# GpSimd's product of the states with C: two operations over two blocks each in place of one over four

## The chip, the cores and the metric

The kernel runs on the 8 cores of one Trainium2 chip as one launch. Each core computes the whole first layer and a share of the second, and no core sends anything to another. The metric is the device time in microseconds of the slowest core.

## The reference, cut to what matters

Two adaLN layers over 1024 tokens of width 256. Layer 0's mixer is a state space scan: 512 channels with 16 states each, and every state is a recurrence over all tokens.

```
dA = jnp.exp(dt[..., None] * A)
dBu = (dt * h)[..., None] * Bp[:, :, None, :]

def step(s, xs):
    dA_t, dBu_t = xs
    s = s * dA_t + dBu_t
    return (s, s)
...
y = jnp.einsum('lben,bln->ble', states, Cp)
y = y + h * D
y = y * jax.nn.silu(gate)
return jnp.einsum('ble,he->blh', y, out_proj_w)
```

The change touches the factor `Cp` of the einsum: each state's values, over all channels and tokens, are multiplied by that state's row of C, and the 16 products are then added.

## The kernel before, in words

The tokens are cut into two halves of 512, early and late. A **step** k is one state number of one half: steps 0 to 15 are the 16 states of the early half, steps 16 to 31 those of the late half. A step has four **blocks** j = 0 to 3 of 128 channels, so a block is 128 partitions by 512 tokens, and the 128 blocks of the program are counted by i = 4k + j. Five queues work on them:

- ScalarE (ACT) makes a block's decays (`decay`, L1289) into a ring of 8 blocks, which a scan frees, and a step's inputs times B (`times_b`, L1300) into two buffers, which TensorE frees.
- TensorE (PE) transposes the inputs of a block into one of three PSUM banks (`input_term`, L723). Block i waits until scan i - 3 is done.
- VectorE (DVE) runs the scan of a block (`scan`, L1758), one instruction, and leaves 512 states per partition in `st_ring`, which holds four steps.
- GpSimd (POOL) multiplies a step's four blocks by the row of C, in place (`times_c`, L1556, one instruction over 128x2048). In the early half it first copies the last column of each block into `carry` (L1553), since the product overwrites it and the late half's scan starts from it. The product waits for the copy's own semaphore. The last two steps are multiplied block by block (`last_times_c`, L1563), and the very last block by VectorE (L1799). After steps 2 to 5 GpSimd has one more product each (`scaled_input`, L1517).
- TensorE adds the products up (`add_state`, L747), by a transpose of each block into four PSUM banks, and VectorE can then scan into that place of the ring again.
- SyncE (SP) loads a row of C on all partitions (`spread_c`, L492) into a ring of four, when the product four steps back is done.

TensorE's order is written out by hand. The function `sums_until` (L767 to L772) says how many blocks are to be added after input block i: up to i = 66 those up to block i - 13, then two more for each input, so that all 64 early blocks are in the banks after input 71; the late half goes on with block i - 13 behind input i, and the last adds follow input 127. The early sums have to be there because VectorE takes them out, gated, in the middle of its scans (`y_out`, L1772): behind scans 70, 71, 72 and 73, and the first of these waits for all 64 sums. Behind inputs 73, 74, 76 and 77 TensorE fills the same four banks with the skip term of the late half, once each has been taken out.

After the last add VectorE takes out the late half's sums, and the output projection, layernorm and the rest of the two layers follow.

The lines that wait for GpSimd's counters: L745 (TensorE, `cmul_done`), L491 (SyncE, `cmul_done`), L1756 (VectorE, `carry_ready`).

Of the kernel before, what the change touches and what calls it, by code (L numbers as in the profile page):

```python
# [15 lines left out]
P = 128  # L16
# [4 lines left out]
HT = 512  # L21
RING = 4
# [3 lines left out]
EC = E // P  # L26
NS = 16
# [35 lines left out]
ALU = mybir.AluOpType  # L63
# [7 lines left out]
def adaln_two_layers(nc, d, out):  # L71
    ctx = ExitStack()
    with ctx:
# [37 lines left out]
        carry = sbt(ctx, "carry", [P, NS, EC])  # L111
# [45 lines left out]
        with ExitStack() as during:  # L157
# [4 lines left out]
            cbc = sbt(during, "cbc", [P, RING, HT])  # L162
# [98 lines left out]
        STEPS = NH * NS  # L261
# [13 lines left out]
        def over(ap, shape):  # L275
            return ap.broadcast_to(shape)
# [74 lines left out]
            "dbu_mm": "PE: dt * h * B of a block in PSUM",  # L351
            "dA_ready": "Act: exp(dt * A) of a block",
            "scan_done": "DVE: states of a block",
            "carry_ready": "Pool: a step's last states of the early half",
            "cmul_done": "Pool: a step's states times C; of the last step each block but the last",
            "cmul_last": "DVE: the last step's last block times C",
            "sum_done": "PE: a block of them added up in PSUM",
            "gate_silu": "Act: tanh of half of a chunk of the gate",
# [90 lines left out]
        s = {name: sem(name) for name in signals}  # L449

        block = ctx.enter_context(nc.Block())

        @block.sync
        def _(sp):
# [31 lines left out]
            def spread_c(k):  # L486
                th, n = k // NS, k % NS
                if n == 0:
                    sp.wait_ge(s["c_stored"], 16 * (th + 1))
                if k >= RING:  # L490
                    sp.wait_ge(s["cmul_done"], k - RING + 1)  # L491
                sp.dma_start(cbc[:, k % RING, :], over(c_rows[n:n + 1, th * HT:(th + 1) * HT], [P, HT]))\  # L492
                    .then_inc(s[f"c_row{k % RING}"], 16)

# [39 lines left out]
        def _(pe):  # L534
# [45 lines left out]
            for n in range(2 * KC):  # L580
                last = mod_column(7, [wcol0[:, k, :] for k in range(KC)], n, 0, n)
# [94 lines left out]
            for c in range(HC):  # L676
                last = nc.tensor.transpose(ps[:, 6, c * P:(c + 1) * P], dtt[:, c, :], ident[:])
# [62 lines left out]
            def add_state(i):  # L740
                k, j = i // EC, i % EC
                if i == TILES - 1:
                    pe.wait_ge(s["cmul_last"], 1)
                else:
                    pe.wait_ge(s["cmul_done"], k + 1 + (j if k == STEPS - 1 else 0))  # L745
                for c in range(HC):
                    last = mm(ps[:, c, j * P:(j + 1) * P], st_ring[:, k % RING, j, c * P:(c + 1) * P], ident[:],  # L747
                              start=False, stop=k % NS == NS - 1 and j == EC - 1, is_transpose=True)
                last.then_inc(s["sum_done"], 1)
# [25 lines left out]
            for i in range(TILES):  # L775
# [14 lines left out]
                if LATE_BC <= i < LATE_BC + EC:  # L790
                    j = i - LATE_BC
                    if j == 0:
                        pe.wait_ge(s["uT_sb"], EC)
                    last = bc_by_tokens(1, j, 7)
# [4 lines left out]
                if COLUMNS <= i < COLUMNS + 6 * KC:  # L799
                    n = i - COLUMNS  # L800
# [3 lines left out]
                    last = mod_column(7, [w[:, n // 4] for w in wcol2], n % 4, int(n >= 2 * KC), n)  # L804
                    if n == 6 * KC - 1:
                        last.then_inc(s["mod_mm"], 1)
                if i in LATE_U:
                    j = LATE_U.index(i)
# [76 lines left out]
            for c in range(HC, TC):  # L885
                last = router_and_ranks(c, 0, E0)
# [5 lines left out]
            for c in range(HC, TC):  # L892
                last = router_and_ranks(c, E0, E0 + P)
# [48 lines left out]
            for c in range(HC):  # L942
                last = square_sum(c)
# [6 lines left out]
            for c in range(HC, TC):  # L950
                last = square_sum(c)
# [516 lines left out]
        def _(pool):  # L1468
            tt = nc.gpsimd.tensor_tensor
            ts = nc.gpsimd.tensor_scalar  # L1470
            step = [0]
# [75 lines left out]


            def times_c(k):
                pool.wait_ge(s["scan_done"], EC * (k + 1))  # L1550
                states = st_ring[:, k % RING]
                if k < NS:
                    nc.gpsimd.tensor_copy(carry[:, k, :], states[:, :, HT - 1]).then_inc(s["carry_ready"], 1)  # L1553
                    pool.wait_ge(s["carry_ready"], k + 1)
                pool.wait_ge(s[f"c_row{k % RING}"], 16 * (k // RING + 1))
                tt(states, states, over(cbc[:, k % RING, :].unsqueeze(1), [P, EC, HT]), ALU.mult).then_inc(s["cmul_done"], 1)  # L1556

            def last_times_c(k, blocks):
                pool.wait_ge(s[f"c_row{k % RING}"], 16 * (k // RING + 1))
                for j in range(blocks):  # L1560
                    pool.wait_ge(s["scan_done"], EC * k + j + 1)
                    states = st_ring[:, k % RING, j, :]
                    last = tt(states, states, cbc[:, k % RING, :], ALU.mult)  # L1563
                    if k == STEPS - 1 or j == EC - 1:
                        last.then_inc(s["cmul_done"], 1)

            for k in range(STEPS):
# [36 lines left out]
        def _(dve):  # L1604
# [141 lines left out]
            def scan(i):  # L1746
                k, j = i // EC, i % EC
                th, n = k // NS, k % NS
                r = k % RING
                dve.wait_ge(s["dA_ready"], i + 1)  # L1750
                dve.wait_ge(s["dbu_mm"], i + 1)
                if k >= RING:
                    dve.wait_ge(s["sum_done"], i - RING * EC + 1)
                first = 0.0
                if th:
                    dve.wait_ge(s["carry_ready"], n + 1)  # L1756
                    first = carry[:, n, j:j + 1]
                V.tensor_tensor_scan(st_ring[:, r, j, :], dA_ring[:, i % (2 * EC), :], ps[:, 4 + i % 3, :], first,  # L1758
                                     ALU.mult, ALU.add).then_inc(s["scan_done"], 1)
# [438 lines left out]
```

## Time and profile before

| | us |
|---|---|
| median of 3 runs | 363.3 (362.92 to 363.36) |
| the profiled execution's own time | 363.01 |
| its span, first to last instruction of the slowest core (core 3) | 361.0 |
| spans of the 8 cores | 356.4 to 361.0 |
| PE busy | 328.9 (91%) |
| DVE busy | 270.7 (75%) |
| ACT busy | 236.4 (65%) |
| POOL busy | 183.8 (51%) |

The profile is one execution, and its rows are those of core 3. 2.0 us of the execution's time lie outside the span. A timeline row gives the start, the duration, engine, line, operation and operands; xN means that N instructions stand in one row, and the duration is then from the first one's start to the last one's end. In brackets stands the idle time before it, and what ended it.

### The profile page before, as it was taken

To read this page: it belongs to the slowest core of one execution; us is meant where nothing else is said; L and a number is where in the kernel's file an instruction comes from. 1 tells how busy PE (TensorE), PEld (TensorE's weight loads), DVE (VectorE), ACT (ScalarE), POOL (GpSimd) and SP (SyncE) were. 2 spreads that over 40 slices of the span, in tenths; PEclk is the share of its full clock that TensorE was granted. 3 is DMA by queue.
4 is the path that set the end of the run, shared out by engine and by line. 5 is a ranking of instruction groups with operands and counts; after the bars stand their busy time and mean duration, and the time that the engine had idled before them with its cause. 6 is when DMAs were issued, how large, how long until landed. Compare 5 with 4: busy or idle time off the path is not lost.

```text
span 361.0 us, 5890 instructions; the slowest of 8 cores (356.4 to 361.0 us)
## 1 busy us (share of the span) xinstructions
PE 328.9 (91%) x2235; PEld 260.6 (72%) x2235; DVE 270.7 (75%) x439; ACT 236.4 (65%) x392; POOL 183.8 (51%) x102
## 2 busy tenths in 40 slices
PE   8899999999989899898799999799879969999795
PEld 3546469988778688796699998687657535677684
DVE  0598469999999999999869799544488558633674
ACT  3684778999999999989959996133155533033321
POOL 1131492999999999799759789400000003000133
PEclk9999999999999999999969999999899977999999
DMA  5806005112021221621551110008994000000000
GB/s 88 280 3 176 1 0 120 46 45 61 29 60 58 63 56 35 232 60 29 127 106 31 59 31 0 2 4 243 331 336 161 0 1 0 2 0 0 2 2 15
DMA packets 11115, 26.11 MB, mean 72 GB/s; under 512 B 2608, under 2 KB 3248, under 8 KB 10320
## 3 DMA queue, kind: packets, MB, share of 16 engines
q1 hardware_dynamic: 10944, 25.72, 24.8%
q8 instruction: 17, 0.28, 0.3%
q14 instruction: 10, 0.08, 0.1%
q10 hardware_dynamic: 144, 0.03, 0.0%
HBM read 25.55 MB, written 0.20 MB: 71 GB/s over the span
## 4 chain that ended last, share of the span: by engine, by line
PE 57%; ACT 19%; DVE 12%; issue 5%; POOL 3%; DMA 3%; SPq 0%; POOLq 0%; DVEq 0%; ACTq 0%
ACT sw L1300 7%; ACT dA_ring L1289 7%; PE ps L723 7%; PE ps L747 7%; DVE st_ring L1758 4%; PE ps L921 4%; PE ps L591 3%; PE ps L762 3%; DMA wcol<-in_wcol_dram 3%; POOL st_ring L1563 2%; PE ps L873 2%; PE ps L721 2%; PE ps L1059 2%; PE ps L550 2%; PE ps L640 2%
## 5 line engine op out<-in xcount | busy, mean ns | idle before, releaser
L1556 POOL TENSOR_TENSOR st_ring<-st_ring,cbc 128x2048 f32<-128x2048 f32 x30 | 136.8, 4562 | 19.0 <-DVE st_ring L1758 14.1
L1300 ACT ACTIVATE sw<-uT,bct 128x512 f32<-128x512 f32 x120 | 85.3, 711 | 9.3 <-PE ps L723 7.5
L1289 ACT ACTIVATE dA_ring<-dt_,aneg 128x512 f32<-128x512 f32 x128 | 90.3, 710 | 0.0
L1758 DVE TENSOR_TENSOR_SCAN st_ring<-dA_ring,carry,ps 128x512 f32<-128x512 f32 x64 | 78.4, 1268 | 7.7 <-PE ps L723 4.0
L723 PE MATMUL ps<-ident,sw 128*128 128x128 f32 x480 | 74.6, 279 | 7.8 <-DVE st_ring L1758 4.8
L1758 DVE TENSOR_TENSOR_SCAN st_ring<-dA_ring,ps 128x512 f32<-128x512 f32 x64 | 74.5, 1206 | 4.2 <-ACT dA_ring L1289 2.4
L747 PE MATMUL ps<-ident,st_ring 128*128 128x128 f32 x512 | 75.5, 277 | 1.1 <-POOL st_ring L1563 1.1
L747 PEld LDWEIGHTS ps<-ident,st_ring 128*128 128x128 f32 x512 | 61.3, 145 | 6.2 <-issue 4.2
L723 PEld LDWEIGHTS ps<-ident,sw 128*128 128x128 f32 x480 | 56.0, 144 | 13.4 <-ACT sw L1300 7.8
L1592 POOL TENSOR_TENSOR ks<-kk,wkt 128x512 f32<-128x512 f32 x2 | 2.6, 1321 | 57.3 <-ACT wkt L1426 57.3
L1601 POOL TENSOR_TENSOR g<-hT,g 128x512 f16<-128x512 f32 (+2 forms) x7 | 7.4, 1054 | 47.4 <-DVE g L2089 47.4
L545 PE MATMUL ps<-zero 128*128 128x512 bf16 x78 | 20.8, 414 | 1.5 <-POOL eps L1482 1.5
L1711 DVE SCALAR_TENSOR_TENSOR hc<-ps,small,hc 128x511 f32<-128x511 f32 (+2 forms) x24 | 17.7, 746 | 1.2 <-POOL hc L1508 0.7
L545 PEld LDWEIGHTS ps<-zero 128*128 128x128 bf16 x78 | 8.1, 106 | 10.8 <-issue 3.1
L598 PE MATMUL ps<-wmix,hT 128*128 128x512 f32 x32 | 15.4, 602 | 0.0
L591 PE MATMUL ps<-hT,wmix 128*128 128x512 f32 x32 | 14.7, 598 | 0.6 <-DVE hT L1668 0.4
L762 PE MATMUL ps<-wo,hc 128*128 128x256 f32 x64 | 15.1, 382 | 0.1
L1621 DVE BATCH_NORM_STATS2 st<-x 128x6 f32<-128x256 f32 x24 | 8.5, 414 | 8.6 <-DMA x<-in_x_dram 8.4
L1088 PE MATMUL ps<-h,w 128*128 128x128 f16 x200 | 12.8, 219 | 0.4
L1465 ACT ACTIVATE hT<-ps 128x512 f32<-128x512 f32 (+2 forms) x7 | 3.8, 551 | 13.9 <-PE ps L1107 13.8
L762 PEld LDWEIGHTS ps<-wo,hc 128*128 128x128 f32 x64 | 11.6, 190 | 1.7 <-issue 0.3
L921 PE MATMUL ps<-wkvif,hT 128*128 128x400 f32 x32 | 11.9, 509 | 1.0 <-ACT hT L1370 1.0
(330 smaller groups left out, 505.8 us busy)
## 6 DMA issues: line engine op xcount, KB each, us to landing
cbc<-c_rows SPq DMA_DIRECT2D x32, 256.0 KB, 3.4
w<-in_w_dram SPq DMA_DIRECT2D x3, 1600.0 KB, 22.7
wmix<-in_win_dram SPq DMA_DIRECT2D x2, 512.0 KB, 7.9
wg<-in_wg_dram SPq DMA_DIRECT2D x1, 1024.0 KB, 9.8
wu<-in_wu_dram SPq DMA_DIRECT2D x1, 1024.0 KB, 12.8
wd<-in_wd_dram SPq DMA_DIRECT2D x1, 1024.0 KB, 15.3
dt_<-in_wcol_dram SPq DMA_DIRECT2D x1, 768.0 KB, 7.6
uT<-in_wcol_dram SPq DMA_DIRECT2D x1, 768.0 KB, 9.1
```

Source lines behind the costliest of these rows:

```text
L545: mm(ps[:, b, :], zero16[:, 0:P], zero16[:, :], start=alone, stop=alone)
L591: last = mm(ps[:, b, :], win[:, k, j * P:(j + 1) * P], hT[:, k, th * HT:(th + 1) * HT], start=k == 0, stop=k == KC - 1)
L598: last = mm(ps[:, b, :], hT[:, k, c * P:(c + 1) * P], win[:, k, E:], start=k == 0, stop=k == KC - 1)
L723: last = nc.tensor.transpose(dst, sw[:, k % 2, c, j * P:(j + 1) * P], ident[:])
L747: last = mm(ps[:, c, j * P:(j + 1) * P], st_ring[:, k % RING, j, c * P:(c + 1) * P], ident[:], start=False, stop=k % NS == NS - 1 and j == ...
L762: last = mm(ps[:, b, (c % 2) * D:(c % 2 + 1) * D], hc[:, j, c * P:(c + 1) * P], wo0[:, j, :], start=j == 0, stop=j == EC - 1)
L921: last = mm(ps[:, b, 0:n], h[:, k], w[:, k, :], start=k == 0, stop=k == KC - 1)
L1289: A(dA_ring[:, i % (2 * EC), :], dt_[:, j, half(th)], ACT.Exp, scale=aneg[:, n, j:j + 1])\
L1300: ins = A(sw[:, k % 2, c, :], uT[:, th * HC + c, :], ACT.Copy, scale=bct[:, th * HC + c, n:n + 1])
L1556: tt(states, states, over(cbc[:, k % RING, :].unsqueeze(1), [P, EC, HT]), ALU.mult).then_inc(s["cmul_done"], 1)
L1711: last = V.scalar_tensor_tensor(out_, ps[:, b, 0:HT - n], small0[:, j, k:k + 1], out_, ALU.mult, ALU.add)
L1758: V.tensor_tensor_scan(st_ring[:, r, j, :], dA_ring[:, i % (2 * EC), :], ps[:, 4 + i % 3, :], first, ALU.mult, ALU.add).then_inc(s["scan_d ...
```

## The change

Of every step but the last two, GpSimd multiplies blocks 0 and 1 as soon as scan 4k + 1 is done, and blocks 2 and 3 after scan 4k + 3. In the early half each product has a copy of its two last columns ahead of it. The semaphores `carry_ready` and `cmul_done` count halves of a step, and who waits for them waits for the half that it needs. The copy of a step's first two blocks now stands behind the wait for the row of C.

```diff
@@ SyncE, spread_c
                 if k >= RING:
-                    sp.wait_ge(s["cmul_done"], k - RING + 1)
+                    sp.wait_ge(s["cmul_done"], 2 * (k - RING + 1))
@@ TensorE, add_state
-                    pe.wait_ge(s["cmul_done"], k + 1 + (j if k == STEPS - 1 else 0))
+                    pe.wait_ge(s["cmul_done"], 2 * k + 1 + (j if k == STEPS - 1 else j // 2))
@@ GpSimd
             def times_c(k):
-                pool.wait_ge(s["scan_done"], EC * (k + 1))
                 states = st_ring[:, k % RING]
-                if k < NS:
-                    nc.gpsimd.tensor_copy(carry[:, k, :], states[:, :, HT - 1]).then_inc(s["carry_ready"], 1)
-                    pool.wait_ge(s["carry_ready"], k + 1)
                 pool.wait_ge(s[f"c_row{k % RING}"], 16 * (k // RING + 1))
-                tt(states, states, over(cbc[:, k % RING, :].unsqueeze(1), [P, EC, HT]), ALU.mult).then_inc(s["cmul_done"], 1)
+                for j in (0, 2):
+                    pair = states[:, j:j + 2, :]
+                    pool.wait_ge(s["scan_done"], EC * k + j + 2)
+                    if k < NS:
+                        nc.gpsimd.tensor_copy(carry[:, k, j:j + 2], pair[:, :, HT - 1]).then_inc(s["carry_ready"], 1)
+                        pool.wait_ge(s["carry_ready"], 2 * k + j // 2 + 1)
+                    tt(pair, pair, over(cbc[:, k % RING, :].unsqueeze(1), [P, 2, HT]), ALU.mult).then_inc(s["cmul_done"], 1)
@@ GpSimd, last_times_c
-                    if k == STEPS - 1 or j == EC - 1:
+                    if k == STEPS - 1 or j % 2:
                         last.then_inc(s["cmul_done"], 1)
@@ VectorE, scan
-                    dve.wait_ge(s["carry_ready"], n + 1)
+                    dve.wait_ge(s["carry_ready"], 2 * n + j // 2 + 1)
```

GpSimd's queue in the early half, steps 1 and 2, with the names of the semaphores that a row waits for (`c_row1` is the row of C in the second place of its ring). Before:

```order
L1553 COPY carry<-st_ring 128x4 [waits scan_done]
L1556 TENSOR_TENSOR st_ring<-st_ring,cbc 128x2048 [waits c_row1,carry_ready]
L1553 COPY carry<-st_ring 128x4 [waits scan_done]
L1556 TENSOR_TENSOR st_ring<-st_ring,cbc 128x2048 [waits c_row2,carry_ready]
L1517 TENSOR_TENSOR u<-dt_,hc 128x512 [waits dt_ready,u_T]
```

Now:

```order
L1556 COPY carry<-st_ring 128x2 [waits scan_done,c_row1]
L1558 TENSOR_TENSOR st_ring<-st_ring,cbc 128x1024 [waits carry_ready]
L1556 COPY carry<-st_ring 128x2 [waits scan_done]
L1558 TENSOR_TENSOR st_ring<-st_ring,cbc 128x1024 [waits carry_ready]
L1556 COPY carry<-st_ring 128x2 [waits scan_done,c_row2]
L1558 TENSOR_TENSOR st_ring<-st_ring,cbc 128x1024 [waits carry_ready]
L1556 COPY carry<-st_ring 128x2 [waits scan_done]
L1558 TENSOR_TENSOR st_ring<-st_ring,cbc 128x1024 [waits carry_ready]
L1517 TENSOR_TENSOR u<-dt_,hc 128x512 [waits dt_ready,u_T]
```

A step of the early half has four instructions where it had two; the elements are the same.

GpSimd's queue where the scans end, steps 28 and 29, the two small operations behind them and steps 30 and 31. Before:

```order
L1556 TENSOR_TENSOR st_ring<-st_ring,cbc 128x2048 [waits c_row0,scan_done]
L1556 TENSOR_TENSOR st_ring<-st_ring,cbc 128x2048 [waits c_row1,scan_done]
L1577 TENSOR_SCALAR modc<-modc 128x2 [waits mod_raw]
L1579 TENSOR_SCALAR modc<-modc 128x2x2
L1563 TENSOR_TENSOR st_ring<-st_ring,cbc 128x512 [waits scan_done,c_row2]
L1563 TENSOR_TENSOR st_ring<-st_ring,cbc 128x512 [waits scan_done] x3
```

Now:

```order
L1558 TENSOR_TENSOR st_ring<-st_ring,cbc 128x1024 [waits scan_done,c_row0]
L1558 TENSOR_TENSOR st_ring<-st_ring,cbc 128x1024 [waits scan_done]
L1558 TENSOR_TENSOR st_ring<-st_ring,cbc 128x1024 [waits scan_done,c_row1]
L1558 TENSOR_TENSOR st_ring<-st_ring,cbc 128x1024 [waits scan_done]
L1579 TENSOR_SCALAR modc<-modc 128x2 [waits mod_raw]
L1581 TENSOR_SCALAR modc<-modc 128x2x2
L1565 TENSOR_TENSOR st_ring<-st_ring,cbc 128x512 [waits scan_done,c_row2]
L1565 TENSOR_TENSOR st_ring<-st_ring,cbc 128x512 [waits scan_done] x3
```

The late half has no copies: a step there has two instructions where it had one. The queues of TensorE, ScalarE, VectorE and SyncE hold the same instructions in the same order; only the values that they wait for are others.

## Rows read from the trace of the kernel before

**Rows 1.** The page: POOL's busy tenths in 40 equal slices of the span.
```profile
POOL 1131492999999999799759789400000003000133
```

**Rows 2.** Windows, early half: us; busy and count of PE, PEld, DVE, ACT, POOL; PEclk, DMA.
```profile
110.00:143.00 33.00, 30.88 (x239) 26.54 (x238) 32.74 (x33) 33.00 (x55) 32.52 (x14) 1.00 0.20 58
```

**Rows 3.** Timeline of POOL, from its last products ahead of the scans to step 2.
```profile
49.73 2.35 POOL L1541 TENSOR_TENSOR wo<-wo,gbc 128x1024 f32<-128x1024 f32 x1
52.04 1.28 POOL L1541 TENSOR_TENSOR wf<-wf,gbc 128x512 f32<-128x512 f32 x1
...
57.76 0.19 POOL L1553 COPY carry<-st_ring 128x4 f32<-128x4 f32 x1 [3.75 <-DVE st_ring L1758]
61.25 4.55 POOL L1556 TENSOR_TENSOR st_ring<-st_ring,cbc 128x2048 f32<-128x2048 f32 x1 [3.30 <-DMA cbc<-c_rows]
65.74 0.20 POOL L1553 COPY carry<-st_ring 128x4 f32<-128x4 f32 x1
66.01 4.55 POOL L1556 TENSOR_TENSOR st_ring<-st_ring,cbc 128x2048 f32<-128x2048 f32 x1
70.51 0.18 POOL L1553 COPY carry<-st_ring 128x4 f32<-128x4 f32 x1
```

**Rows 4.** Timeline of POOL, the products of steps 15 and 16.
```profile
137.79 9.11 POOL L1556 TENSOR_TENSOR st_ring<-st_ring,cbc 128x2048 f32<-128x2048 f32 x2
```

**Rows 5.** Timeline of PE: step 15's adds, blocks 0 and 1, then 2 and 3.
```profile
142.66 1.04 PE L747 MATMUL ps<-ident,st_ring 128*128 128x128 f32 x8
...
143.97 1.04 PE L747 MATMUL ps<-ident,st_ring 128*128 128x128 f32 x8
```

**Rows 6.** Timeline of DVE: the first early sum taken out.
```profile
145.12 0.69 DVE L1772 SCALAR_TENSOR_TENSOR gate<-ps,gate 128x512 f32<-128x512 f32 x1
```

**Rows 7.** Timeline of PE: an add of step 10, block 2, and the input behind it.
```profile
122.17 0.60 PE L747 MATMUL ps<-ident,st_ring 128*128 128x128 f32 x4
123.47 0.63 PE L723 MATMUL ps<-ident,sw 128*128 128x128 f32 x4 [0.71 <-DVE st_ring L1758]
```

**Rows 8.** Timeline of ACT: the last wait for PE among the decays.
```profile
155.91 0.72 ACT L1300 ACTIVATE sw<-uT,bct 128x512 f32<-128x512 f32 x1 [1.38 <-PE ps L723]
```

**Rows 9.** Timeline of DVE: a stretch of the late half in which it waits for ACT.
```profile
168.53 3.73 DVE L1758 TENSOR_TENSOR_SCAN st_ring<-dA_ring,carry,ps 128x512 f32<-128x512 f32 x3 [0.42 <-ACT dA_ring L1289]
```

**Rows 10.** Timeline of POOL, steps 28 and 29, then 30 and 31.
```profile
211.38 9.26 POOL L1556 TENSOR_TENSOR st_ring<-st_ring,cbc 128x2048 f32<-128x2048 f32 x2 [1.66 <-DVE st_ring L1758]
...
221.00 9.08 POOL L1563 TENSOR_TENSOR st_ring<-st_ring,cbc 128x512 f32<-128x512 f32 x7
```

**Rows 11.** The chain that ended last: start, us, what; step 29's last scan.
```profile
214.73 1.27 DVE st_ring L1758
```

**Rows 12.** Timeline of PE: the last 14 adds.
```profile
223.42 4.99 PE L747 MATMUL ps<-ident,st_ring 128*128 128x128 f32 x44
228.91 0.66 PE L747 MATMUL ps<-ident,st_ring 128*128 128x128 f32 x4 [0.50 <-POOL st_ring L1563]
230.13 1.09 PE L747 MATMUL ps<-ident,st_ring 128*128 128x128 f32 x8 [0.56 <-POOL st_ring L1563]
```

**Rows 13.** Timeline of DVE: the last block's product, and the late sums taken out.
```profile
226.49 1.24 DVE L1799 TENSOR_TENSOR st_ring<-st_ring,cbc 128x512 f32<-128x512 f32 x1
231.33 2.48 DVE L1772 SCALAR_TENSOR_TENSOR gate<-ps,gate 128x512 f32<-128x512 f32 x4 [3.60 <-PE ps L747]
```

**Rows 14.** Windows of core 3 (first two rows) and of core 5.
```profile
176.90:180.30 3.40, 1.55 (x15) 1.55 (x15) 2.99 (x3) 3.40 (x6) 2.02 (x2) 1.00 1.02 273
180.30:187.10 6.80, 6.80 (x34) 6.80 (x35) 3.84 (x3) 2.63 (x5) 4.21 (x1) 0.50 0.64 119
...
176.90:180.30 3.40, 1.74 (x17) 1.74 (x17) 2.79 (x3) 3.40 (x7) 2.02 (x2) 1.00 0.71 221
180.30:187.10 6.80, 6.80 (x66) 6.80 (x66) 6.56 (x6) 5.59 (x10) 5.72 (x2) 1.00 0.50 121
```

More of the change, by code:

```diff
@@ L353, in adaln_two_layers @@
             "scan_done": "DVE: states of a block",
-            "carry_ready": "Pool: a step's last states of the early half",
-            "cmul_done": "Pool: a step's states times C; of the last step each block but the last",
+            "carry_ready": "Pool: half of a step's last states of the early half",
+            "cmul_done": "Pool: half of a step's states times C; of the last step each block but the last",
             "cmul_last": "DVE: the last step's last block times C",
```

## The prediction

> **What bounds the kernel now.** I read the page's slices first, then the windows of the scans, then GpSimd's timeline, and last where TensorE and VectorE meet it. GpSimd is busy for half of the span only, but its slices show 9 tenths or more from the seventh to the sixteenth [rows 1], and in the window from 110 to 143 us it is busy 32.52 of 33.0 us, beside ScalarE with 33.00 and VectorE with 32.74 [rows 2]. So the early half of the scans has three saturated engines. ScalarE sets the pace there, and GpSimd runs behind it without a gap: a step is a copy and a product, and one starts where the other ends (65.74, 66.01, 70.51) [rows 3]. The reader is to see that GpSimd starts late, since its first product waits until 61.25 for the row of C, and has no idle time in which to make that good.
>
> Two places wait for it. The first is the seam between the halves: step 15's product starts at 137.79 and ends at 142.34 (two products take 9.11, the first of them 4.55 as at 61.25) [rows 3, 4]. TensorE adds that step's blocks 0 and 1 at 142.66 and its blocks 2 and 3 from 143.97 to 145.01 [rows 5], and VectorE takes the first early sum out at 145.12 [rows 6]. GpSimd is 0.3 us early for block 0 and 1.63 us early for block 2. That is all the slack there is. The second place is the end: step 29's last scan ends at 216.00 [rows 11], its product at 220.64, the last seven products run from 221.00 to 230.08 [rows 10], and TensorE's last adds wait 0.50 and 0.56 us for them and end at 231.22 [rows 12]. VectorE has idled 3.60 us by then [rows 13].
>
> **The early half: more work for a full engine.** The elements are the same; the instructions double. Three terms:
>
> 1. Each of 16 steps gets a second copy. From a copy's start to the start of its product is 0.27 us (65.74 to 66.01) [rows 3]; the copy of two columns instead of four is priced like that, as both are all fixed cost. +0.27 a step.
> 2. Each product becomes two. The 128x1024 product at 49.73 is followed 2.31 us later by the next, the 128x2048 product at 66.01 4.50 us later [rows 3]. 2 x 2.31 - 4.50 = +0.12 a step.
> 3. Step 0's copy ran at 57.76, while the row of C was awaited until 61.25 [rows 3]. Now it stands behind that wait: +0.27 once.
>
> So 16 x 0.39 + 0.27 = 6.5 us: GpSimd finishes step 15 at 142.34 + 6.51 = 148.85. Its waits can't absorb any of that, for it has none in the early half.
>
> The Trainium skill (GPSIMD Engine Reference, section 3.1) gives 4497 ns for a two-input product of 2048 elements at about 2.6 cycles each, at the 1.2 GHz of its specifications; an estimate from it is 4437 ns of elements and 60 ns for an instruction. By it term 2 is 0.06 and not 0.12, the delay below 4.0 us and the time 365.5. The row of 4.55 us agrees with its total, and the two starts decide the share.
>
> TensorE uses the first half of a step earlier than it could, and needs it less: what it needs at the seam is the second half. Block 2 of step 15 can be added from 148.88 on instead of 143.97: a delay of **4.9 us**. On the way there some adds are late too. A step takes GpSimd 4.77 now (65.74 to 70.51) [rows 3], so step 10 ends five steps ahead of step 15, at 142.34 - 5 x 4.77 = 118.5, and would end at 118.5 + 0.27 + 11 x 0.39 = 123.1, where TensorE adds its block 2 at 122.17. The input behind that add waits 0.71 us for a scan anyway [rows 7], and it covers this; without that cover the same lateness would only be paid earlier, since GpSimd's own chain fixes the end of step 15.
>
> Does the delay reach the end? Behind the late y_out on VectorE stand all the late scans; behind TensorE's late adds stand inputs 71 on; ScalarE can only run ahead by eight decays and two buffers of inputs. At 155.91 it already waits 1.38 us for TensorE [rows 8], so it is at that limit and shifts with the rest. From about 164 VectorE waits for ScalarE now and then (0.42) [rows 9], but ScalarE is late by then as well. I count nothing back. SyncE's rows of C for steps 16 to 19 and the large loads behind them start up to 6.5 us later, behind `cmul_done`; a row still goes out four steps ahead of its product, and the loads are first read at block 95, a whole half of the late scans later.
>
> **The late half and the end: a gain.** There GpSimd waits for scans, and a step costs only the 0.12 of term 2, in idle time. At the end the first product of step 29 runs beside its last two scans, so behind 216.1 only 2.31 us are left: 218.4 instead of 220.6. The two small operations (0.39) and the seven products (9.08) then end at 227.9 instead of 230.08 [rows 10]. TensorE no longer waits; it goes through its last 14 adds in one row. The 11 of rows 12 take 4.99, so (4.99 - 0.60) / 10 = 0.44 from one to the next, and 13 x 0.44 + 0.60 = 6.3: 223.42 to 229.74, against 231.22. The last block's product on VectorE is ready at 227.73 [rows 13], in time. TensorE is late next, and the gain is **1.5 us**, less than the 2.2 that GpSimd gains.
>
> **Sum.** 363.01 + 4.9 - 1.5 = **366.4 us**, against the profiled execution's 363.01; the median of the three runs, 363.3, is 0.3 above that, which I leave inside the range. Bounds: term 2 at nothing gives a delay of 0.03 + 17 x 0.27 - 1.63 = 3.0 and 364.5; products at their own recorded 2.35 instead of their spacing make it 0.20, the delay 6.2 and the time 367.7. I take 0.12 since it is the spacing that a full queue repeats.
>
> **Rivals.**
>
> *A. TensorE's clock falls in the new gap.* The last three halves before the seam would end at 143.7, 146.3 and 148.9 (2.58 apart, half of 4.77 + 0.39), each followed by two adds and an input, so TensorE would wait three times for 1 us or more. The trace shows such a dip: busy 1.55 of 3.4 us before 180.30, and the granted clock is then 0.50 (1.2 GHz) for 6.8 us. On core 5 the same dip (1.74 of 3.4) is followed by 1.00 [rows 14]. VectorE starts 3 instructions in that stretch on core 3 and 6 on core 5, so it costs two or three scans, about 3 us, where TensorE is full. Behind the seam VectorE sets the pace (scans and y_outs), so I price it at half: 366.4 + 1.5 = 367.9. Against it: a dip does not always bring it, and the slowest core already pays for one.
>
> *B. The surcharge is hidden, only the gain is left: faster.* Place: the start of step 15's product. The delay is 16 x surcharge - 1.33 us, so under 0.18 us a step it is below the gain of 1.5, and with all of it hidden the time is 361.5. For it: the recorded copy is under 0.2 us, and part of it may lie under the product ahead. Against it: the starts 65.74 and 66.01 already count that overlap, and the product waits for the copy.
>
> The Trainium skill (Perfetto Trace Analysis, section Optimizing Scalar/DVE Operations) says that instructions of an engine that isn't saturated but causes bubbles elsewhere may be broken up, so that work completes sooner. Taken for GpSimd as a whole, busy half of the span, it gives B's 361.5; taken by stages it holds for the end alone, and 32.52 of 33.0 speaks against it before the seam.
>
> *C. The change doesn't bring the early start at the end.* If the first product of step 29 can't start beside the scans (the row of C not there, or step 28 still running), the delay stands alone: 367.9. Against it: from step 18 on GpSimd waits for the scan each time, 1.66 us before step 28 [rows 10].
>
> *D. Little changes:* delay and gain within 0.7 us of each other, a surcharge of 0.14 to 0.22 a step. About 363.3.
>
> **Chances.** Forecast 0.68 (its own range 364.4 to 367.8), A 0.14, C 0.05, B 0.08, D 0.05. A measurement of this kernel can tell about 0.2%, 0.7 us, from no change. Faster by more 0.08, within 0.05, slower 0.87. The range leaves out B and D and the far ends of the costs: 364.0 to 369.0.
>
> **What would show it.** In the profile after: 60 products of 128x1024 with 2.31 us from start to start, and 32 copies; step 15's second product ending near 148.9; before the first y_out a wait of VectorE of about 4.9 us that was not there, and waits of TensorE's adds for GpSimd of 1 to 2 us from 141 to 149; ScalarE's waits for TensorE grown by as much; at the end an unbroken row of 14 adds. Step 15 ending before 145 would refute terms 1 and 2; ending near 149 with scans after 164 not later than before would refute the passage of the delay; a granted clock of 0.50 behind 148 is A.

## The result, and the profile after

| | before | after |
|---|---|---|
| median, us | 363.33 (362.92 to 364.00) | 368.81 (368.06 to 368.99, 4 runs) |
| ratio, 95% interval | | 1.0144 [1.0118, 1.0170] |
| profiled execution, its span | 363.01, 361.0 (core 3) | 368.66, 366.3 (core 7) |
| spans of the 8 cores | 356.4 to 361.0 | 361.0 to 366.3 |

The change makes the kernel slower by 5.5 us; 366.4 was forecast, and the range reached to 369.0. In some executions the cores of one die run at a lower granted clock throughout and the time is some per cent longer; ratios, intervals and mean spans here leave these out. The rows of after are those of core 7. Its `times_c` has the copy in L1556 and the product in L1558; the scan is L1760 and y_out L1774.

The page's slices, and the window of the early scans; they answer to [rows 1, 2].

```profile
POOL 1130674999999999999959889200000002000033
```
```profile
110.00:143.00 33.00, 30.22 (x221) 24.53 (x220) 32.51 (x32) 32.98 (x55) 31.96 (x27) 1.00 0.18 50
```

GpSimd is as full as before, and its unbroken run of nines is longer, slices 8 to 20 where it was 8 to 16 (the prediction let it begin at the seventh, which is a 2): it does the same elements for longer. Its timeline shows the first steps, as [rows 3]:

```profile
59.92 0.19 POOL L1556 COPY carry<-st_ring 128x2 f32<-128x2 f32 x1 [6.73 <-DMA cbc<-c_rows]
60.19 2.36 POOL L1558 TENSOR_TENSOR st_ring<-st_ring,cbc 128x1024 f32<-128x1024 f32 x1
62.49 0.18 POOL L1556 COPY carry<-st_ring 128x2 f32<-128x2 f32 x1
...
65.33 2.36 POOL L1558 TENSOR_TENSOR st_ring<-st_ring,cbc 128x1024 f32<-128x1024 f32 x1
67.63 0.19 POOL L1556 COPY carry<-st_ring 128x2 f32<-128x2 f32 x1
...
70.48 2.37 POOL L1558 TENSOR_TENSOR st_ring<-st_ring,cbc 128x1024 f32<-128x1024 f32 x1
...
144.90 0.20 POOL L1556 COPY carry<-st_ring 128x2 f32<-128x2 f32 x1
145.18 11.68 POOL L1558 TENSOR_TENSOR st_ring<-st_ring,cbc 128x1024 f32<-128x1024 f32 x5
```

The first copy waits for the row of C and is 0.27 us ahead of its product. A step takes 70.48 - 65.33 = 5.15 us, where it took 4.77. The product at 145.18 is the last of step 15. TensorE and VectorE at the seam, as [rows 5, 6]:

```profile
142.46 1.09 PE L747 MATMUL ps<-ident,st_ring 128*128 128x128 f32 x8 [1.05 <-POOL st_ring L1558]
...
145.03 1.09 PE L747 MATMUL ps<-ident,st_ring 128*128 128x128 f32 x8 [1.04 <-POOL st_ring L1558]
145.95 0.60 PE L723 MATMUL ps<-ident,sw 128*128 128x128 f32 x4
147.59 1.09 PE L747 MATMUL ps<-ident,st_ring 128*128 128x128 f32 x8 [1.03 <-POOL st_ring L1558]
148.52 1.04 PE L723 MATMUL ps<-ident,sw 128*128 128x128 f32 x8
```
```profile
144.08 1.28 DVE L1760 TENSOR_TENSOR_SCAN st_ring<-dA_ring,carry,ps 128x512 f32<-128x512 f32 x1 [0.73 <-ACT dA_ring L1289]
148.79 0.69 DVE L1774 SCALAR_TENSOR_TENSOR gate<-ps,gate 128x512 f32<-128x512 f32 x1 [3.43 <-PE ps L747]
```

The last three pairs of adds ahead of the take-out each wait about 1 us for a product; the pair before them waits 0.16 us. Between two of them stands one input and then nothing, until GpSimd ends it. VectorE has idled 3.43 us when the first early sum can be taken out. ScalarE's timeline there and behind it, as [rows 8]:

```profile
146.59 0.72 ACT L1300 ACTIVATE sw<-uT,bct 128x512 f32<-128x512 f32 x1 [2.64 <-PE ps L723]
...
153.18 0.72 ACT L1300 ACTIVATE sw<-uT,bct 128x512 f32<-128x512 f32 x1 [1.56 <-PE ps L723]
...
159.58 0.72 ACT L1300 ACTIVATE sw<-uT,bct 128x512 f32<-128x512 f32 x1 [1.37 <-PE ps L723]
```

Its waits for TensorE make 5.6 us from 130 to 170 us, where they made 1.5 before: 4.0 us more, so the engine that sets the pace is held too.

The seam on all cores, from the timelines, each time counted from the end of scan 0 of its core:

| core | 0 | 1 | 2 | 3 | 4 | 5 | 6 | 7 |
|---|---|---|---|---|---|---|---|---|
| before: first product starts | 7.66 | 7.69 | 4.85 | 7.48 | 4.85 | 7.65 | 7.93 | 7.83 |
| before: first take-out | 91.37 | 91.39 | 91.36 | 91.35 | 91.35 | 91.37 | 91.61 | 91.54 |
| after: first product starts | 6.84 | 8.28 | 5.99 | 7.83 | 6.51 | 8.02 | 7.85 | 7.23 |
| after: first take-out | 95.42 | 96.86 | 94.56 | 96.40 | 95.06 | 96.57 | 96.45 | 95.83 |

Before, the take-out comes at 91.4 to 91.6 whether the row of C lands early or late. After, it comes 88.58 us behind the first product on every core, to 0.03 us: GpSimd's chain from the landing of its first row of C now fixes it, and each core is late by as much as its row is. On average that is 4.5 us, on core 3 5.0, on core 7 4.5. The lateness of scan 91 against core 5 of before is the same as that of the take-out within 0.05 us on every core (core 7: 4.48), so nothing is won back there. On cores 1 and 4, whose clock doesn't fall between the seam and the last scan, that scan is still 5.49 and 3.68 us late, as scan 88 was (5.49 and 3.69): the delay passes to the end in full.

The end, in the timelines of POOL, PE and DVE, as [rows 10, 12, 13]:

```profile
215.09 7.13 POOL L1558 TENSOR_TENSOR st_ring<-st_ring,cbc 128x1024 f32<-128x1024 f32 x3 [0.63 <-DVE st_ring L1760]
...
222.59 8.65 POOL L1565 TENSOR_TENSOR st_ring<-st_ring,cbc 128x512 f32<-128x512 f32 x7
```
```profile
227.13 6.28 PE L747 MATMUL ps<-ident,st_ring 128*128 128x128 f32 x56
```
```profile
230.20 1.58 DVE L1801 TENSOR_TENSOR st_ring<-st_ring,cbc 128x512 f32<-128x512 f32 x1
233.51 2.48 DVE L1774 SCALAR_TENSOR_TENSOR gate<-ps,gate 128x512 f32<-128x512 f32 x4 [1.73 <-PE ps L747]
```

The last 14 adds run in one row of 6.28 us. From the last scan to the last add is 1.53 to 1.57 us less than before on each of the 8 cores.

A delay of 4.5 us and a gain of 1.55 explain 3 of the 5.5 us. Most of the rest lies behind the adds: 366.3 - 233.4 = 132.9 us on core 7, against 361.0 - 231.2 = 129.8 on core 3 before. Windows of that stage, first of core 3 before, then of core 7 after (columns as in [rows 2]):

```profile
293.00:299.80 6.80, 6.58 (x16) 3.37 (x16) 3.88 (x13) 0.16 (x1) 0.00 (x0) 0.50 0.00 1
299.80:303.20 3.40, 3.08 (x8) 1.08 (x8) 3.37 (x7) 0.31 (x2) 2.73 (x3) 1.00 0.00 0
303.20:306.60 3.40, 3.40 (x10) 2.54 (x9) 3.27 (x6) 2.51 (x3) 0.00 (x0) 0.50 0.00 0
```
```profile
295.60:312.70 17.10, 16.77 (x34) 8.66 (x35) 11.28 (x23) 3.02 (x5) 2.72 (x3) 0.50 0.00 0
```

TensorE's granted clock is 0.50 (1.2 GHz) for 10.2 of 13.6 us before, and for 17.1 us without a break after. It isn't core 7 alone: in these two executions the time behind the last add is 129.3 us before and 131.5 after in the mean over the 8 cores.

### The profile page after: what moved, and what is told of

It reads as the page before. It is cut to its first block, busy times and chain, and to the rows that moved or that the text cites. A ratio compares the mean times of both kernels' runs of the same rounds, so it can differ in the third digit from the quotient of the medians.

```text
span 366.3 us, 5936 instructions; the slowest of 8 cores (361.0 to 366.3 us)
## 1 busy us (share of the span) xinstructions
PE 332.9 (91%) x2235; PEld 261.7 (71%) x2235; DVE 272.0 (74%) x439; ACT 237.2 (65%) x392; POOL 190.2 (52%) x148
## 4 chain that ended last, share of the span: by engine, by line
PE 58%; POOL 17%; ACT 11%; DVE 8%; issue 5%; POOLq 0%; DVEq 0%; ACTq 0%
POOL st_ring L1558 14%; PE ps L747 7%; PE ps L723 6%; PE ps L762 4%; ACT sw L1300 4%; ACT dA_ring L1289 4%; PE ps L921 3%; PE ps L591 3%; PE ps L545 3%; PE ps L873 2%; PE ps L721 2%; PE ps L1059 2%; PE ps L640 2%; PE ps L550 2%; PE ps L1014 2%
## 5 line engine op out<-in xcount | busy, mean ns | idle before, releaser
L1558 POOL TENSOR_TENSOR st_ring<-st_ring,cbc 128x1024 f32<-128x1024 f32 x60 | 141.6, 2378 | 11.5 <-DVE st_ring L1760 8.6
L1760 DVE TENSOR_TENSOR_SCAN st_ring<-dA_ring,carry,ps 128x512 f32<-128x512 f32 x64 | 78.5, 1269 | 8.7 <-ACT dA_ring L1289 3.4
L723 PE MATMUL ps<-ident,sw 128*128 128x128 f32 x480 | 74.7, 280 | 7.0 <-DVE st_ring L1760 4.0
L1760 DVE TENSOR_TENSOR_SCAN st_ring<-dA_ring,ps 128x512 f32<-128x512 f32 x64 | 74.5, 1206 | 4.3 <-ACT dA_ring L1289 2.5
L723 PEld LDWEIGHTS ps<-ident,sw 128*128 128x128 f32 x480 | 56.0, 144 | 12.6 <-ACT sw L1300 6.5
```

Of the source, the lines that this page charges most:

```text
L723: last = nc.tensor.transpose(dst, sw[:, k % 2, c, j * P:(j + 1) * P], ident[:])
L1558: tt(pair, pair, over(cbc[:, k % RING, :].unsqueeze(1), [P, 2, HT]), ALU.mult).then_inc(s["cmul_done"], 1)
```

## The experiments

The **theory**: GpSimd's early half is a chain without slack, so its surcharge adds up (a second copy 0.27 a step, a second product 0.12) and the last step's second half reaches the seam late, where TensorE and VectorE are held; the late half's split gives 1.5 us back. Rivals: the seam's clock fall; a price that lies in one of the two parts alone; a wait of VectorE's take-out alone.

Twelve runs of eleven kernels were made, on four chips, in groups that share the runs of the kernel before on their chip. "Span" is the mean over all cores and the executions that the ratio uses (4 to 12 of each run), and "half clock" is 2 x (1 - mean granted clock) x span, the time at 1.2 GHz that would lose a core's TensorE as much clock (in the first four runs' profiles stretches of 11 to 15 us at a granted clock of 0.81 are in it), both as the difference to the kernel before in the same group. "Seam" is the lateness of scan 88 in the profiled execution, against core 5 of before; "chain" runs from the first product's start to step 15's end (81.12 us before, where the row lands late).

| kernel | ratio [95%] | span | half clock | chain | seam, 8 cores |
|---|---|---|---|---|---|
| early_pairs | 1.0144 [1.0059, 1.0229] | +4.6 | +0.9 | 87.33 | 2.28 to 4.95 |
| late_pairs | 0.9972 [0.9929, 1.0015] | -0.9 | +1.7 | as before | -0.02 to 0.36 |
| one_copy_two_products | 1.0013 [0.9994, 1.0032] | +0.4 | +0.1 | 83.38 | -0.01 to 1.44 |
| two_copies_one_product | 1.0106 [1.0034, 1.0178] | +3.5 | +1.0 | 84.90 | 0.96 to 5.41 |
| change_again | 1.0111 [1.0077, 1.0145] | +3.8 | +2.7 | 87.33 | 4.80 to 5.29 |
| late_pairs_again | 0.9990 [0.9959, 1.0021] | -0.4 | +2.1 | as before | -0.02 to 0.06 |
| pairs_to_7 | 1.0099 [1.0060, 1.0138] | +3.2 | +5.7 | | 0.45 to 3.19 |
| after_takeout_later | 1.0127 [1.0100, 1.0155] | +3.7 | +3.2 | 87.34 | 1.81 to 5.43 |
| change_sums_later_2 | 1.0046 [1.0017, 1.0075] | +0.8 | +2.2 | 87.37 | -0.73 to 2.13 |
| change_sums_later_3 | 1.0031 [0.9998, 1.0064] | +0.3 | +2.9 | 87.37 | -0.52 to 1.71 |
| before_sums_later_3 | 0.9987 [0.9967, 1.0006] | -1.0 | -0.8 | 81.1 | -0.53 to -0.47 |
| late_pairs_sums_later_3 | 0.9975 [0.9950, 1.0000] | -1.3 | +1.4 | as before | -0.52 to -0.49 |

change_again is the changed kernel once more. Its seam is read from six cores, since on cores 4 and 5 the granted clock was 0.81 through most of the scans. Expected were 3.1 us more of mean span and no more than 1.5 us more at half clock; the rival, a clock that falls more often behind the seam, wanted 4.5 or more and 3 or more. The run lies between them, with 3.8 and 2.7.

### The two halves alone

`early_pairs` and `late_pairs` split the products of one half of the tokens and leave the other half as before; the counters follow.

```diff
+        def in_pairs(k):
+            return k < NS          # early_pairs; late_pairs: k >= NS
+        def products_until(k):
+            return k + sum(in_pairs(n) for n in range(k))
```

> Pairs in steps 0 to 15 only. Theory: the whole delay at the seam (4.7 us in the mean over the cores) and no gain at the end, so 1.5 us more than the full change: 370.3, with the last adds waiting for GpSimd twice as before. Rival (the gain at the end is made by fewer waits after a late seam, not by the pairs): same as the full change, 368.8.

> Pairs in steps 16 to 29 only; the early half has one copy and one product a step as before. Theory (GpSimd's early chain sets the seam, pairs at the end let it finish beside the scans): no delay at the seam, first early sum taken out 91.4 us after scan 0's end as before, an unbroken row of 14 last adds, and 1.5 us less than before: 361.8. Rival (smaller GpSimd instructions cost the other engines something wherever they stand): 363 to 364. Rival (part of the 5.5 us of the change comes from pairs in the late half): over 364.

The early half alone has the loss at the seam, and the row of adds at the end is broken as before, in the trace. The time doesn't separate it from the full change: the ratio is 1.0144 here and 1.0144 there, where 370.3 against 363.3 would be 1.019, and the interval holds both. PE of core 0:

```profile
225.84 5.00 PE L755 MATMUL ps<-ident,st_ring 128*128 128x128 f32 x44
231.34 0.66 PE L755 MATMUL ps<-ident,st_ring 128*128 128x128 f32 x4 [0.50 <-POOL st_ring L1586]
232.56 1.09 PE L755 MATMUL ps<-ident,st_ring 128*128 128x128 f32 x8 [0.57 <-POOL st_ring L1586]
```

The late half alone is late at the seam by 0.36 us at most, and has the whole gain at the end (core 0):

```profile
225.66 6.28 PE L755 MATMUL ps<-ident,st_ring 128*128 128x128 f32 x56
```

From the last scan to the last add is 1.53 to 1.57 us less than before on every core. So both parts are where the theory puts them. But the gain doesn't arrive in full: mean spans fall by 0.9 us here and by 0.4 in the repeat, and neither ratio is distinguishable from no change. The two runs have 1.7 and 2.1 us more at half clock.

> Pairs in the late half only, again, for a narrower interval. Theory: mean span of a core 1.5 us below before, ratio 0.996, interval under 1. Rival (no gain that can be measured): interval around 1.

That expectation failed: the ratio is 0.9990, its interval lies around 1, and the rival has it.

### The two parts of the surcharge

```diff
# one_copy_two_products, early half; late half as before
+                    nc.gpsimd.tensor_copy(carry[:, k, :], states[:, :, HT - 1])
+                for j, blocks in ((0, 2), (2, 2)): product
# two_copies_one_product, early half; late half as before
+                    for j in (0, 2):
+                        nc.gpsimd.tensor_copy(carry[:, k, j:j + 2], states[:, j:j + 2, HT - 1])
+                tt(states, states, ...)
```

> Early half: one copy of all four columns after the fourth scan, then two products of two blocks; late half as before. Only the split of the product is left. Theory: GpSimd's chain from its first product to the end of step 15 grows by 16 x 0.12 = 1.9 us, slack 1.6, so a delay of 0.3 and 363.6. Rival (an instruction's split costs most of the surcharge, the copy little): chain longer by 4 us or more, 366.

> Early half: two copies of two columns, each waited for, then one product of four blocks; late half as before. Only the second copy is left. Theory: chain longer by 15 x 0.27 = 4.05 us (step 0's copies run while the row of C is awaited), so a delay of 2.4 and 365.8. Rival (a copy lies under the product ahead of it): chain longer by under 1.5 us, no delay, 363.3. Rival (the late seam makes TensorE's clock fall somewhere later): the time is above 366.5 while the delay at the seam is 2.4.

POOL's timeline of the first, then of the second:

```profile
60.71 4.68 POOL L1565 TENSOR_TENSOR st_ring<-st_ring,cbc 128x1024 f32<-128x1024 f32 x2 [1.31 <-DMA cbc<-c_rows]
65.32 0.20 POOL L1559 COPY carry<-st_ring 128x4 f32<-128x4 f32 x1
65.61 4.69 POOL L1565 TENSOR_TENSOR st_ring<-st_ring,cbc 128x1024 f32<-128x1024 f32 x2
```
```profile
64.81 0.42 POOL L1560 COPY carry<-st_ring 128x2 f32<-128x2 f32 x2
65.32 4.55 POOL L1563 TENSOR_TENSOR st_ring<-st_ring,cbc 128x2048 f32<-128x2048 f32 x1
69.89 0.43 POOL L1560 COPY carry<-st_ring 128x2 f32<-128x2 f32 x2
```

A split product lengthens the chain by (83.38 - 81.12) / 16 = 0.14 us, a second copy by (84.90 - 81.12) / 15 = 0.25 (the first step's copies lie ahead of the first product). The two add up to 87.15, and the change has 87.33. The small copies are the dearer part, nearly two thirds of the surcharge with next to no elements.

Both expectations of the delay were too small on the cores whose row lands late: 0.9 to 1.4 us against 0.3, and 3.7 to 3.9 against 2.4. The slack of 1.6 us was read on core 3, for a step's second half. Behind a whole product all four adds are still to come, 2.56 us from step 15's end to the take-out; behind a half two are, 1.25 us. Five cores of the kernel before (0, 1, 5, 6, 7) have 2.56 or 2.57 there already: on them the slack for a second half is 1.3 us, and for a whole product there is none.

On two cores of two_copies_one_product the prediction's rival A can be seen. TensorE waits 2.16 us for step 15's product, and its clock falls at 148.9 us on core 3 and at 149.6 on core 4:

```profile
149.60:153.00 3.40, 3.40 (x18) 3.40 (x17) 0.28 (x1) 2.05 (x4) 3.40 (x1) 0.50 0.37 58
```

The first take-out comes 88.9 us behind the first product on these two, where the other cores have 87.5: 1.4 us, close to the 1.5 that the rival was priced at.

### How much of the chain is enough

`pairs_to_7` splits the early steps 0 to 7 and all late ones.

> Pairs in steps 0 to 7 and in the late half; steps 8 to 15 whole. Theory (the chain is a sum over steps): GpSimd's chain grows by 8 x 0.39 + 0.25 = 3.2 us or, by the runs so far, 0.2 + 8 x 0.39; the end of step 15 is then followed by four adds (2.56 us) and not two (1.25), so the delay at the seam is 3.2 less 0 to 1 for cores with an early row: 2.5 in the mean, mean span +1.0. Rival (only the last steps before the seam matter, an early lag is made good): no delay.

The first take-out comes 86.8 us behind the first product, where the change has 88.58. Eight steps of surcharge less are 3.1 us, and 1.3 us go the other way, since behind a whole product all four adds are still to come (2.57 us from step 15's end to the take-out, against 1.25). So the chain adds up over the steps, and it doesn't matter that these splits end 40 us ahead of the seam: on average it is 2.1 us late, against 4.5. The time lies above that share, 3.2 us on the mean span where 1.0 was expected, with 5.7 us more at half clock.

### Where the lateness enters

`after_takeout_later` keeps the change, and moves VectorE's take-outs and the skip terms behind them four blocks back. TensorE's sums stay where they are.

```diff
-EARLY_GATED = 70, 71, 72, 73
-LATE_SKIP = 73, 74, 76, 77
+EARLY_GATED = 74, 75, 76, 77
+LATE_SKIP = 77, 78, 79, 80
```

> The full change, and VectorE takes the early sums out four blocks later (behind scans 74 to 77, the late skip terms behind inputs 77 to 80). Theory (the cost is all in the meeting at the seam): four scans, 4.7 us, are moved into the wait, so the first take-out comes about 96.1 us after scan 0's end without a wait of VectorE for more than 1 us; a bubble of about 1 us where the late sums start; mean span about 0.5 us below before, 363 on a chip where before is 363.3. Rival (GpSimd's longer chain holds the ring of states or TensorE's queue up elsewhere too): as slow as the full change.

**My theory of the seam failed here.** The time didn't come back: 1.0127, and where the row lands late the seam is 4.4 to 4.6 us late (5.4 on core 6, whose clock falls at 154.2). By the change's 88.58 us it would be 4.9 to 5.0, so four blocks gave back some 0.5 us. PE and DVE of core 5:

```profile
145.88 1.09 PE L747 MATMUL ps<-ident,st_ring 128*128 128x128 f32 x8 [1.04 <-POOL st_ring L1558]
146.81 0.60 PE L723 MATMUL ps<-ident,sw 128*128 128x128 f32 x4
148.45 1.09 PE L747 MATMUL ps<-ident,st_ring 128*128 128x128 f32 x8 [1.04 <-POOL st_ring L1558]
```
```profile
147.50 1.28 DVE L1760 TENSOR_TENSOR_SCAN st_ring<-dA_ring,carry,ps 128x512 f32<-128x512 f32 x1 [1.29 <-PE ps L723]
150.07 3.62 DVE L1760 TENSOR_TENSOR_SCAN st_ring<-dA_ring,carry,ps 128x512 f32<-128x512 f32 x3 [1.28 <-ACT dA_ring L1289]
153.61 0.67 DVE L1774 SCALAR_TENSOR_TENSOR gate<-ps,gate 128x512 f32<-128x512 f32 x1
```

No wait stands ahead of y_out any more, and VectorE is late all the same: its scans now wait for TensorE's inputs (L723), which stand behind adds that wait for GpSimd, and for ScalarE, which has waited 2.64 us for the same inputs. VectorE's 3.43 us in the profile after were only the last of two holds. So the next kernels move both, TensorE's sums and the take-outs, by three or two blocks.

```diff
-        FIRST_SUM, LAG, HURRY = 16, 13, 39
+        FIRST_SUM, LAG, HURRY = 16, 13, 42
-EARLY_GATED = 70, 71, 72, 73
-LATE_SKIP = 73, 74, 76, 77
+EARLY_GATED = 73, 74, 75, 76
+LATE_SKIP = 76, 77, 78, 79
```

> The change as it is, with TensorE's hurry through the early sums (all 64 in after input 74 instead of 71), VectorE's four takings-out (behind scans 73 to 76) and the skip terms (behind inputs 76 to 79) all three blocks later. Three blocks are about 4.1 us at that place. Theory: the delay enters at the seam through both queues together, TensorE's adds in order and the take-out, and moving the take-out alone left TensorE's half of it. So the lateness behind the seam (4.0 to 5.3 us on most cores) should fall to 0 to 1.2, the 1.5 us at the end stays, and the ratio to the kernel before goes from 1.011 to 1.014 down to 0.997 to 1.003. Rival: what is late is carried on by the ring of four steps, since the late sums can only begin behind the skip terms; then scan 80, which needs the first of them, is still 2 us or more late, and the ratio stays at 1.006 or more.

> The same with two blocks instead of three (all 64 sums in after input 73, takings-out behind scans 72 to 75, skip terms behind inputs 75 to 78), about 2.8 us. Theory: lateness behind the seam 1.2 to 2.5 us, ratio 1.002 to 1.007. Rival of the ring: as with three blocks, 1.006 or more.

> Control: the same three blocks later in the kernel before, where nothing waits for GpSimd at the seam. Theory: nothing to gain, and at most 1 us lost where scan 80 waits for the first late sum: ratio 0.999 to 1.003. If the kernel before was itself held by GpSimd on most cores, it would be faster: under 0.998.

VectorE of core 5, in change_sums_later_3:

```profile
142.88 5.96 DVE L1760 TENSOR_TENSOR_SCAN st_ring<-dA_ring,carry,ps 128x512 f32<-128x512 f32 x5
149.61 0.69 DVE L1774 SCALAR_TENSOR_TENSOR gate<-ps,gate 128x512 f32<-128x512 f32 x1 [0.78 <-PE ps L747]
```

Five scans run where a gap was, and 0.78 us of waiting is left. The chain is as long as ever (87.33 on this core). With the 88.58 us of the change, this core's row (7.61) would make it 4.8 us late, and it is 1.0; core 0's (8.26) 5.5, and it is 1.7. So 3.8 us came back for three blocks. The loss enters at the meeting of GpSimd's chain with the adds and the take-out together, and slack there absorbs it. The ring of four steps, the rival, carries none of it: in the control scan 80 is early, not late. With two blocks, core 0's row (7.78) would make 5.0 us and it is 2.1 late, so 2.9 came back; the cores below my 1.2 to 2.5 are those whose row landed by 5.3. The control shows that the kernel before had about 0.5 us to gain there: scan 88 is 0.5 us early on all cores, with rows from 4.69 to 7.81, so this part isn't GpSimd's. As much of the 3.8 may be the same gain. The control's ratio is not distinguishable from no change.

The version that the runs point to has both: the split in the late half alone, and the sums three blocks later.

> Two operations a step in the late half alone (the early half as before), with the early sums, their taking-out and the skip terms three blocks later as in change_sums_later_3. Theory: both gains add up, for they lie in different places: about 0.5 us behind the seam (the lateness of scan 88 against the kernel before was -0.52 on all undisturbed cores of the control) and 1.55 us at the end, together some 2.0 us on every core whose clock stays up: ratio 0.9945 to 0.998. Rival: TensorE's time at half clock grows by about 2 us a core, as in the two runs of late_pairs (26.9 against 25.2, 20.0 against 17.8), and gives back about half: 0.997 to 1.000.

In the profiled execution the two gains add up exactly: counted from scan 0, the last add is 2.07 us earlier than on core 5 of before, on the three cores whose clock stays up through the scans. The median is 362.35, and the interval ends at 1.0000: the largest fall of the mean span in the study, and at the edge of what its runs can tell from the kernel before. Mean spans fall by 1.3 us and not by 2.1, with 1.4 us more at half clock.

## Why the prediction was right, and what it missed

**The bound.** GpSimd had no slack in the early half, and its step went to 5.15 us (5.16 forecast).

**The three terms.** Term 1 was 0.27 and is 0.25; term 2 was 0.12 and is 0.14; term 3 was 0.27, and the first two rows of GpSimd's timeline after show it. The chain grew by 6.2 us and starts 0.27 later: 6.5, as forecast. An estimate from the figures of the Trainium skill (GPSIMD Engine Reference, section 3.1) puts term 2 at 0.06; the runs measure 0.14, so the spacing of two products in the trace was the better price.

**The delay at the seam.** 4.9 us was forecast from core 3, and core 3 has 5.0. What the step left out is that the value belongs to one core's row of C: with rows that land 6.0 to 8.3 us behind scan 0, the cores pay 3.2 to 5.5. The slowest core paid 4.5, a little less than forecast. That it passes to the end in full is shown by cores 1 and 4. Which queue carries it was put rightly in the prediction (VectorE's y_out and TensorE's inputs behind late adds) and wrongly in my first theory after it, which counted on the take-out alone.

**The end.** 1.5 us was forecast, 1.55 measured on all cores, by the late half alone. The Trainium skill (Perfetto Trace Analysis, section Optimizing Scalar/DVE Operations) says of ScalarE and VectorE that breaking up instructions may help where the engine isn't saturated but causes bubbles on others. Carried over to GpSimd, the traces agree stage by stage: 1.55 us gained where GpSimd waited for scans, and 2.3 to 5.0 us lost where it was full.

**The rivals.** A expected a fall of the clock behind the seam. In the profile after there is none on any core between the seam and 182.9 us; it did come on two cores of two_copies_one_product and on one of after_takeout_later, so A is real on single cores, but it isn't what made this result. B, C and D are refuted by the chain of 87.33 us and by the unbroken row of adds.

**What failed** is a term that the sum didn't have: it took the stage behind the last add as unchanged. The forecast was 2.4 us too low, and 368.81 lies 0.2 below the upper end of the range, which was drawn for GpSimd's costs and a clock fall at the seam, and not for this; that it held is in part luck. On the slowest core of the profiled executions the account is +4.5 (seam), -1.55 (end), -0.8 (scan 0 of core 7 ends at 52.96, that of core 3 before at 53.77) and +3.1 (behind the adds), 5.3 in all. Both cores spend the same 6.8 us at half clock in the late scans and 3.4 near 252 us; behind that it is 17.1 us against 10.2. Over the cores and executions of one kernel (those of the table), 1 us more at half clock goes with 0.43 to 0.56 us more of span, so 6.9 us make 3.0 to 3.9.

That this is more than one bad execution is shown in part. All eight runs of kernels with the split in the late half have 1.4 to 5.7 us more at half clock than the kernel before in their group; the four kernels without it have -0.8 to +1.0. In the profiled executions a fall of 3.4 us between 230 and 275 us stands on 2 of 8 cores before and on 6 of 8 after; over all profiled executions, on 55 of 72 cores with the split in the late half and on 7 of 40 without it. It begins 19.7 to 21.6 us behind the last add each time. Between the last add and the end, core 1 takes 130.7 us after, with it, and 128.8 before, without it and with the same falls behind: 1.9 us. On core 5 of late_pairs_again against core 5 of before it is 130.4 and 128.9, 1.5 us. So, as an estimate, 0.6 falls more a core at 1.5 to 1.9 us each give back about 1 us of the 1.55 that the late half's split gives. That the split brings it is shown by late_pairs against the kernel before; why a last add 1.55 us sooner lets the clock fall more often was not found, since no kernel moved the last adds alone. The repeat of the change on another chip gave 1.0111, 4.0 us, where the result has 5.5 and the forecast had 3.1. The parts for it, 4.5 - 1.55 + 1.3 from 2.7 us at half clock, make 4.3 on the mean core, and 3.8 were measured.

## What to carry to other kernels

Splitting an instruction so that its consumer starts earlier is worth its surcharge only in stages where the engine waits; read its busy share by stage, since 51% over the span hid a stage of 98%. On a full engine the surcharge of each step adds up and comes due at the first place that needs the last step, so find that place and its slack on every core, not on the slowest alone. There, moving one consumer isn't enough if a second one stands in order in front of the same data: moving both by three blocks gave back 3.8 us where moving one by four gave back 0.5.

## What the runs showed of the hardware

The row of C for step 0 is issued 1.46 to 1.50 us behind scan 0 on every core, before and after, and over all runs its product starts 4.7 to 8.3 us behind that scan. Before the change that spread of 3.6 us for the same 256 KB shows in the take-out by 0.26 us at most; after it, it decides how late a core is at the seam.

A fall of TensorE's clock to 0.50 (1.2 GHz) in the late scans costs nearly half its length. On the cores where it lasts 3.4, 6.8 and 10.2 us, the way from scan 88 to scan 127 takes 1.65, 3.3 and 4.9 us longer than on core 5 of before, whose clock stays up, within 0.05 us and in every kernel here, cores 4 and 5 of change_again aside.

The last products of VectorE and GpSimd, each with two inputs of 128x512, don't run at the same time. A product of that size takes VectorE 0.66 to 0.71 us in most places of the kernel. Beside GpSimd's it is recorded with 1.24 us before and 1.58 after, and on every core of every run it ends 0.55 us behind the GpSimd product that was under way when it started: 227.73 behind 227.18 on core 3 before, 231.78 behind 231.23 on core 7 after. It goes the other way too. Before, the GpSimd product that starts at 227.14, while VectorE's runs, takes 1.72 us, and the other six 1.26 to 1.28, which makes the 9.08 us of [rows 10]. After, VectorE's product starts beside the last of the seven, and they take 8.65. The forecast's 9.08 for them was 0.4 too much, which TensorE's row of adds hid.
